# One core, a cross-attention and a mixture-of-experts layer: routing inside attention with a DRAM region per expert, 128-row tiles and adding scatters

## The diff under test

Routing moves into the steps of attention. For each pair of batches VectorE and GpSimd rank the eight logits, TensorE adds up how many rows came before in each expert, and the place that follows is final at once, since each expert has a region of 4,096 rows in DRAM. GpSimd scatters each pair's rows four times over (two batches, two choices) into these regions, with the row's home and its eight shares as nine more words behind the 256 values. The normalised rows are also stored, at home, in an accumulator in DRAM. VectorE alone picks for the last two pairs (`pick_alone`), and the last one is routed in the expert block. Then a table of tiles is made and the tail of each region is filled.

A tile has 128 rows, there are 63, and SyncE loads one with a plain transfer. The two halves of the second layer's weights stand side by side, so that one matmul of 512 columns serves both. Each tile's results are scaled by the share and scattered onto the accumulator with an adding transfer; GpSimd copies the row codes out of the tile early, and waits for each scatter to land before it issues the next. The end loads the accumulator alone, normalises, scales and adds the residual, with the rows of one partition standing together in DRAM.

```diff
-TS = 256
+TS = 128
 NT = (2 * B * S + E * (TS - 1)) // TS
...
+K = 2
+ROOM = 4096
+XROW = D + 1 + E
+SPARE = B * S
+PICK = 14
...
+def pick_experts(nc, dve, r, c, q):
+    dve.wait_ge(c["chain"], PICK // 2 * q + 6)
+    flat = r["order"][:].rearrange("p b e -> p (b e)").unsqueeze(1).to_broadcast([S, K, 2 * E])
+    nc.vector.tensor_tensor(r["pick"][:].rearrange("p k b e -> p k (b e)"), flat, r["which"][:],
+                            ALU.is_equal).then_inc(c["picked"], 2)
+def order_experts(nc, pool, r, c, q):
+    V, base = nc.gpsimd, PICK // 2 * q
+    chain = c["chain"]
+    above, level, part = r["above"][:], r["level"][:], r["part"][:]
+    V.tensor_tensor(r["gap"][:], r["logits"][:], r["most"][:].to_broadcast([S, 2, E]), ALU.subtract).then_inc(chain, 1)
+    pool.wait_ge(c["compared"], q + 2)
+    V.tensor_tensor(level, level, r["lower"][:].unsqueeze(1).to_broadcast([S, 2, E, E]), ALU.mult).then_inc(chain, 1)
+    pool.wait_ge(chain, base + 2)
+    V.tensor_tensor(above, above, level, ALU.add).then_inc(chain, 1)
+    pool.wait_ge(chain, base + 3)
+    V.tensor_tensor(above[:, :, :, 0:4], above[:, :, :, 0:4], above[:, :, :, 4:8], ALU.add).then_inc(chain, 1)
+    pool.wait_ge(chain, base + 4)
+    V.tensor_tensor(above[:, :, :, 0:2], above[:, :, :, 0:2], above[:, :, :, 2:4], ALU.add).then_inc(chain, 1)
+    pool.wait_ge(chain, base + 5)
+    V.tensor_tensor(r["order"][:].unsqueeze(3), above[:, :, :, 0:1], above[:, :, :, 1:2], ALU.add).then_inc(chain, 1)
...
+    pool.wait_ge(c["weighed"], q + 2)
+    V.tensor_tensor(r["kept"][:], r["weight"][:], r["both"][:], ALU.mult).then_inc(chain, 1)
...
+def spread_rows(nc, pool, r, c, xs, q, b, known, count):
+    V, base = nc.gpsimd, PICK // 2 * q
+    stage = r["stage"]
+    pool.wait_ge(c["shared"], q + 2)
+    reached(pool, c["spread"], 32 * q)
...
+    home = r["home"][:, b:b + 2, :] if isinstance(b, int) else r["home"][:, bass.ds(b, 2), :]
+    V.tensor_copy(stage[:, :, D:D + 1].bitcast(I32), home).then_inc(c["chain"], 2)
...
+    for n in range(2):
+        for k in range(K):
+            V.indirect_dma_start(xs, bass.IndirectOffsetOnAxis(ap=r["slot"][:, n, k:k + 1], axis=0),
+                                 stage[:, n, :], None).then_inc(c["spread"], 16)
...
+def pick_alone(nc, dve, r, c, q, base):
...
+    V.tensor_tensor(r["pick"][:].rearrange("p k b e -> p k (b e)"), flat, r["which"][:], ALU.is_equal).then_inc(lone, 1)
+    dve.wait_ge(lone, base + 6)
...
+def weigh(nc, act, r, c, q):
+    act.wait_ge(c["chain"], PICK // 2 * q + 1)
+    nc.scalar.activation(r["weight"][:], r["gap"][:], ACT.Exp).then_inc(c["weighed"], 2)
+def stage_rows(nc, act, r, c, X, q, b):
+    reached(act, c["spread"], 32 * q)
+    reached(act, c["rows_in"], 16 * q)
+    for n in range(2):
+        last = nc.scalar.activation(r["stage"][:, n, 0:D], X[:, b + n, :], ACT.Identity, scale=r["rstd2"][:, b + n, :],
+                                    bias=r["shift2"][:, b + n, :])
+    last.then_inc(c["staged"], 2)
...
+def store_rows(sp, r, c, acc, q, b):
+    homes = acc[0:B * S, :].rearrange("(s b) d -> b s d", b=B)
+    sp.wait_ge(c["staged"], q + 2)
+    for n in range(2):
+        sp.dma_start(homes[b + n], r["stage"][:, n, 0:D]).then_inc(c["rows_in"], 16)
...
+def read_ranks(nc, dve, r, c, q):
+    dve.wait_ge(c["ranked"], q + 2)
+    nc.vector.tensor_tensor(r["prod"][:], r["pick"][:].rearrange("p k b e -> p b k e"),
+                            r["ranks"][:, 0:2].unsqueeze(2).to_broadcast([S, 2, K, E]), ALU.mult).then_inc(c["prodded"], 2)
+    nc.vector.tensor_copy(r["run"][:], r["ranks"][0:1, 2, :]).then_inc(c["counted"], 2)
...
+def place_rows(nc, dve, r, c, q):
+    V = nc.vector
+    dve.wait_ge(c["prodded"], q + 2)
+    V.tensor_reduce(r["place"][:].unsqueeze(3), r["prod"][:], AX.X, ALU.add).then_inc(c["reduced"], 2)
+    dve.wait_ge(c["chain"], PICK // 2 * q + 11)
+    V.reciprocal(r["share"][:], r["sum"][:]).then_inc(c["shared"], 2)
+    dve.wait_ge(c["reduced"], q + 2)
+    reached(dve, c["spread"], 32 * q)
+    V.tensor_copy(r["slot"][:], r["place"][:]).then_inc(c["placed"], 2)
...
+def rank_rows(nc, pe, r, c, q):
+    MM, both, ranks = nc.tensor.matmul, r["both"], r["ranks"]
+    pe.wait_ge(c["chain"], PICK // 2 * q + 7)
+    reached(pe, c["counted"], q)
+    for n, last in ((0, "before"), (1, "before"), (2, "all")):
+        MM(ranks[:, n, :], r["one"][:], r["run"][:], start=True, stop=False)
+        if n > 0:
+            MM(ranks[:, n, :], r["all"][:], both[:, 0, :], start=False, stop=False)
+        done = MM(ranks[:, n, :], r[last][:], both[:, min(n, 1), :], start=False, stop=True)
+    done.then_inc(c["ranked"], 2)
...
+            if pick and (not isinstance(i, int) or i < B + 2):
+                if isinstance(i, int) and i == 6:
+                    pool.wait_ge(router_set, 2)
+                pool.wait_ge(most_out, i - 4)
+                order_experts(nc, pool, rt, rc, i - 6)
+            if spread:
+                spread_rows(nc, pool, rt, rc, xs, first_of(i), first_of(i), filled, 6)
...
+                here = not isinstance(i, int) or i < B + 2
+                if n == 0 and pick and here:
+                    compare_logits(nc, dve, rt, rc, i - 6)
+                if n == 9 and pick and here:
+                    pick_experts(nc, dve, rt, rc, i - 6)
+                if n == 9 and pick and not here:
+                    dve.wait_ge(most_out, i - 4)
+                    pick_alone(nc, dve, rt, rc, i - 6, 0)
+                if n == 11 and pick:
+                    read_ranks(nc, dve, rt, rc, i - 6)
+                if n == (2 if not isinstance(i, int) or i < B + 2 else 11) and spread:
+                    place_rows(nc, dve, rt, rc, first_of(i))
...
+                if n == SLOTS and pick:
+                    pe.wait_ge(a_top[14], i + 1 if later else min(i + 1, B))
+                    rank_rows(nc, pe, rt, rc, i - 6)
...
+    def fill_tails(eng, experts):
+        for e in experts:
+            at = eng.value_load(fill_row[0:1, e:e + 1], min_val=0, max_val=(E - 1) * ROOM + B * S)
...
+        store_rows(sp, r, c, acc, B - 2, B - 2)
+        sp.wait_ge(fill_known, 1)
+        fill_tails(sp, range(0, E // 2))
+        sp.wait_ge(tabled, 2)
+        sp.wait_ge(c["spread"], 32 * B)
+        sp.wait_ge(filled, 16 * (2 * E - 1))
...
+        def load(i, u):
+            at = sp.value_load(tile_row[0:1, i:i + 1] if isinstance(i, int) else tile_row[0:1, bass.ds(i, 1)],
+                               min_val=0, max_val=E * ROOM + (E - 2) * TS)
+            if not isinstance(i, int) or i >= 2:
+                sp.wait_ge(turned, i - 1)
+                sp.wait_ge(meta_set, i - 1)
+            sp.dma_start(xr[:, u, :], xs[bass.ds(at, P), :]).then_inc(rows_in[u], 16)
...
+                pool.wait_ge(norm_in, 32)
+                pool.wait_ge(rows_in[w], landed)
+                G.tensor_copy(code[:, w, :], xr[:, w, D:XROW]).then_inc(meta_set, 1)
+            if second:
+                made, stored = counted(i), counted(16 * (i - 1))
+                pool.wait_ge(norm_in, 32)
+                pool.wait_ge(y_scaled, made)
+                reached(pool, y_stored, stored)
+                G.tensor_copy(put_now[:], meta[:, w, 0:1].bitcast(U32)).then_inc(put_set, 1)
+                put = counted(i)
+                pool.wait_ge(norm_in, 32)
+                pool.wait_ge(put_set, put)
+                G.indirect_dma_start(acc, bass.IndirectOffsetOnAxis(ap=put_now[:], axis=0), ys[:, w, :], None,
+                                     compute_op=ALU.add).then_inc(y_stored, 16)
...
-                    for s in range(SUB):
-                        out = yb[w][s][:, 0:D]
-                        tok = slice(s * P, (s + 1) * P)
-                        MM(out, hh[:, w, f, tok], w2h[:, e2, f, :], start=(f == 0), stop=False)
-                        MM(out, hh[:, w, f, tok], w2l[:, e2, f, :], start=False, stop=False)
-                        last = MM(out, hl[:, w, f, tok], w2h[:, e2, f, :], start=False, stop=(f == FC - 1))
+                    both = yb[w][:].rearrange("p (k d) -> p k d", k=K)
+                    if f == 0:
+                        MM(both, hh[:, w, f, :], w2[:, e2, f, :, :], start=True, stop=False)
+                    last = MM(yb[w][:, 0:D], hl[:, w, f, :], w2[:, e2, f, 0, :], start=False, stop=False)
+                    if f > 0:
+                        last = MM(both, hh[:, w, f, :], w2[:, e2, f, :, :], start=False, stop=(f == FC - 1))
...
+        def fetch(q):
+            act.dma_start(flat[:, q, :], w2_rows[:, q * quarter:(q + 1) * quarter, :].rearrange("p b n -> p (b n)")).then_inc(w2_in, 16)
+        fetch(0)
+        stage_rows(nc, act, r, c, X, B - 2, B - 2)
+        weigh(nc, act, r, c, B - 2)
+        act.wait_ge(fill_known, 1)
+        fill_tails(act, range(E // 2, E))
+        for q in range(1, 4):
+            fetch(q)
...
+            if second:
+                act.wait_ge(held, i)
+                act.wait_ge(y_out, i)
```

(216 more changed lines are left out.)

705 lines of the change are left out of this document (222 added, 483 removed).

## The computation

```python
# x (32,112,256), ctx (32,375,256); 16 heads of 16; 8 experts of 256 -> 1024 -> 256, 2 per row; all float32
def attention(x, ctx, mask):
    xn = layernorm(x)
    q, k, v = heads(xn @ Wq.T + bq), heads(ctx @ Wk.T + bk), heads(ctx @ Wv.T + bv)
    scores = where(mask == 0, -1e10, einsum('bhqd,bhkd->bhqk', q, k) * 16 ** -0.5)
    return x + einsum('bhqk,bhkd->bhqd', softmax(scores), v) @ Wo.T + bo

def experts(x):
    h = layernorm(x).reshape(-1, 256)                    # 3,584 rows
    vals, idx = top_k(h @ router_w.T + router_b, 2)
    share = softmax(vals)
    out = zeros_like(h)
    for e in range(8):
        cw = sum(where(idx == e, share, 0), -1)          # 0 for a row that did not pick e
        y = gelu(h @ w1[e].T + b1[e]) @ w2[e].T + b2[e]
        out = out + y * cw[:, None]
    return x + layernorm2(out + h) * ln_w + ln_b
```

## Baseline

| what | value |
|---|---|
| median of 3 runs | 1215.72 us (1211.03 to 1217.63) |
| the profiled execution | 1213.23 us, span 1211.3 us |
| TensorE busy | 1014.7 us (84%) |
| VectorE busy | 855.1 us (71%) |
| ScalarE busy | 549.4 us (45%) |
| GpSimd busy | 431.8 us (36%) |
| DMA | 149.17 MB, mean 123 GB/s |
| mean granted TensorE clock | 0.937 of full speed |

### Its profile

How to read it: one execution, slowest core, us unless ns; L and a number is a source line. 1 busy time by engine, 2 the same in 40 slices (tenths; PEclk the granted TensorE clock), 3 DMA queues, 4 the chain that set the end, 5 groups by cost and what they waited for, 6 DMA issues and landing times. The chain is left out here.

```text
span 1211.3 us, 32661 instructions
## 1 busy us (share of the span) xinstructions
PE 1014.7 (84%) x10534; PEld 798.9 (66%) x10535; DVE 855.1 (71%) x2534; ACT 549.4 (45%) x1241; POOL 431.8 (36%) x428
## 2 busy tenths in 40 slices
PE   1589999999999999999999315999999999999371
PEld 1356666666766666666766214888888888888351
DVE  5687777778777877777786694666666666666268
ACT  1256666666666666666665102333333333333143
POOL 4332323232332323233230043344444444442165
PEclk9689999999999999999999656999999999999786
DMA  9644656565555555655552422111111111120494
GB/s 214 157 140 138 174 157 169 155 172 155 166 166 161 169 148 172 165 159 166 161 149 78 172 118 86 37 52 52 43 43 52 52 43 43 52 50 30 113 252 144
DMA packets 131273, 149.17 MB, mean 123 GB/s; under 512 B 37324, under 2 KB 117016, under 8 KB 130072
## 3 DMA queue, kind: packets, MB, share of 16 engines
q1 hardware_dynamic: 123992, 130.06, 38.8%
q0 software_dynamic: 6720, 18.36, 4.9%
q10 hardware_dynamic: 512, 0.12, 0.1%
HBM read 94.03 MB, written 54.35 MB: 122 GB/s over the span
## 5 line engine op out<-in xcount | busy, mean ns | idle before, releaser
L579 DVE CUSTOM_DVE_ANT_0 sa<-sa,mask_add 112x375 f32<-112x375 f32 x512 | 270.8, 569 | 33.6 <-PE sa L755 33.2
L423 ACT ACTIVATE pt<-sb 125x448 f32<-125x448 f32 x384 | 208.8, 545 | 122.8 <-PE sb L771 95.7
L1294 ACT ACTIVATE g<-hb,b 128x256 f32<-128x256 f32 x280 | 117.3, 470 | 269.2 <-PE hb L1258 269.2
L755 PE MATMUL sa<-stack 96*112 96x375 f16 x512 | 159.7, 345 | 45.7 <-DVE top L579 23.7
L1324 DVE CAST hh<-g 128x512 f16<-128x512 f32 x140 | 69.4, 496 | 122.6 <-ACT g L1294 122.6
L1256 PE MATMUL hb<-xt,w1h 128*128 128x256 f16 x560 | 153.7, 274 | 1.7 <-DVE xt L1317 1.7
L1257 PE MATMUL hb<-xt,w1h 128*128 128x256 f16 x560 | 153.7, 274 | 0.0
L1258 PE MATMUL hb<-xt,w1l 128*128 128x256 f16 x560 | 153.6, 274 | 0.0
L1270 PE MATMUL yb<-w2h,hh 128*128 x560 | 152.6, 273 | 0.0
L1272 PE MATMUL yb<-w2h,hl 128*128 x560 | 152.6, 273 | 0.0
L1271 PE MATMUL yb<-w2l,hh 128*128 x560 | 152.6, 273 | 0.0
(11 more groups left out here) (231 smaller groups left out, 2243.7 us busy)
## 6 DMA issues: line engine op xcount, KB each, us to landing
stack<-spill SPq DMA_DIRECT2D x192, 149.8 KB, 3.2
w_in<-in_w SPq DMA_DIRECT2D x32, 512.0 KB, 4.6
ct<-in_ctxT SPq DMA_DIRECT2D x32, 375.0 KB, 3.2
spill<-kh SPq DMA_DIRECT2D x64, 187.5 KB, 3.4
w_halves<-w_out SPq DMA_DIRECT2D x32, 256.0 KB, 3.3
spill<-qh SPq DMA_DIRECT2D x64, 112.0 KB, 2.5
y<-y SPq DMA_DIRECT2D x16, 448.0 KB, 11.8
spill<-kl SPq DMA_DIRECT2D x32, 187.5 KB, 3.5
```

What stands on the lines that cost most here:

```text
L423: nc.scalar.activation(pt[0:KC, n % RING, :], sbk[n % NS][0:KC, 0:HG * S], ACT.Exp, scale=SCORE_SCALE).then_inc(b_exp[n], 1)
L579: V.tensor_tensor_reduce(sa[h % NA][0:S, 0:T], sa[h % NA][0:S, 0:T], mask_add[:], 1.0, -3.0e38, ALU.add, ALU.max, top[:, u, h:h + 1]).then ...
L755: MM(sa[h % NA][0:S, 0:T], stack[0:96, u, h // 2, T + q:T + q + S], stack[0:96, u, h // 2, 0:T], start=True, stop=True).then_inc(a_scored[ ...
```

## Expected

TensorE was taken to bound the two long stages, attention and expert, with loose time in routing and combining. 1215.7 - 42 - 36 - 30 + 16 = 1124 us; likeliest 1130 us, 8 in 10 between 1090 and 1185.

## Measured

Run time went up by 6.7%.

The changed kernel took 1295.81 us (1294.34 to 1296.26, 4 runs) beside 1214.18 us for the kernel before: 1.067 times the time, 95% interval 1.0636 to 1.0703. It is slower by 82 us where 86 us less were forecast. The profiled execution's span is 1294.4 us, 83.1 us longer than the one before.

The account below looks back on a forecast made before the run.

Parts of the forecast that it names:

- The expert stage was to take 5.5 us a tile: Expert stage: 63 tiles of 128 rows for 35 of 256, at 5.5 us each, 346 us, minus 42 us.
- short matmuls hide their weight loads: Expert stage: matmuls of 112 columns with 128x128 weights start 0.05 us apart, their column rate, so loading weights adds no time.
- The case named against the forecast: Expert stage: serial adding scatters of 8 us instead of 3.6 set it at 504 us, kernel near 1280; slower 0.08.
- The 3.6 us set down for the kernel before: Scatters of the kernel before: time from issue to landing, with issue 1.07 us and landing 2.5 us.
- Between the stages 36 us were to go: Routing between attention and expert stage: about 30 short VectorE steps, four scatters, tails, one load; 25 us for 61.
- The combining was to lose 30 us: After the expert stage: a third of the bytes read, no weighted sum, normalisation stays; 54 us for 84.
- Attention was to pay 16 us: Attention: GpSimd's extra work fits; VectorE, TensorE and in-order waits on the ranks cost about 0.5 us a step, plus 16.

## Afterwards

### Why the prediction was wrong

The main cause of the outcome is a ring of waits between ScalarE and VectorE in the expert stage. The change gave ScalarE the scaling of each tile's results by the row's share and put it between the gelus of two tiles. The scaling waits for VectorE's last pass over the results; VectorE makes that pass behind the splits of the next tile, and those wait for that tile's gelus. One turn takes 8.0 us while GpSimd adds the bias and 7.0 us afterwards, where TensorE takes 6.3 us a tile once the ring is gone. The stage grew from 388.3 to 469.1 us, by 80.8 us; the other three stretches of the kernel add up to 2.3 us more. With the same scaling done one tile later, after the second pair of the next tile's gelus, the stage took 398.3 us, and the kernel 0.990 times the kernel before on the same chip, where the unaltered change took 1.055 times it on another chip (its stage there 472.1 us).

Point by point:

- The expert stage was to take 5.5 us a tile and 346 us in all, 42 us less, because TensorE bounds it. This step failed twice. It took for granted that TensorE stays the bound once the tile is halved, and summed each engine's work without following the order in which ScalarE and VectorE wait for each other: that cost 70.8 us, shown by the later scaling. And TensorE's own tile is 6.3 us even then (398.3 us for 63 tiles), not 5.5. By the trace, part of this is a register load of the next tile's expert in the middle of each tile of TensorE's program: it takes 0.31 us in the median, and the weight load behind it waits, 28.0 us in all, 0.44 us a tile. How much of that reaches the matmuls, and the rest of the difference, was not isolated.
- That short matmuls hide their weight loads was right: those of 128 columns start 0.055 us apart, those of 256 columns in the kernel before 0.11 us.
- The case named against the forecast was the adding scatter: at 8 us from issue to landing, the scatters, one behind the other, were to set the stage, with an end near 1280 us. That the kernel did end near there, at 1296 us, is a coincidence, as the mechanism was another. A scatter lands 3.8 us after its issue begins, not 8, and with scatters that only store the stage shrank by 11.5 us, to 457.6 us. The 3.6 us set down for the kernel before was misread, too: it adds the issue of 1.07 us to a landing of 2.5 us that already counts from the start of the issue, as the changed kernel's last scatter shows: its issue begins at 1234.55 us and takes at least 1.57 us, and the chain of waits has it landed 3.83 us after that beginning, at 1238.38 us.
- Between the stages 36 us were to go; 12 went, 60.1 to 48.5 us. The sum there held steps and transfers, but not what they wait for. VectorE stands still for 11.9 us, from 714.4 to 726.3 us, up to the join of all engines between attention and the expert block; at the join behind attention in the kernel before it waited 1.6 us. What holds the join was not isolated: GpSimd issues four scatters of the last pair but one there, up to 720.0 us. Behind it, two transfers share the DMA engines with 6 MB of the second layer's weights, requested at 736.2 us. The last scatter of the routing takes 9.3 us to land, and the first tile's rows, asked for at 746.7 us, are transposed at 756.0, while a row load takes 2.1 us in the median of the stage. DMA moved 388 GB/s from 740 to 760 us. No run took the weights out of these transfers' way, so that cause is read from the trace only.
- The combining was to lose 30 us and lost 16. The forecast left out that the last two adding scatters land one behind the other, 3.7 and 3.8 us in the chain after the last matmul, before the sums can be loaded.
- Attention was to pay 16 us and paid 30. Up to the last batch's output it is 26.4 us longer, 0.8 us for each of 32 steps where 0.5 was estimated. In its tail the last batch's normalisation waits 3.5 us for GpSimd's power, which stands behind four scatters in GpSimd's program. What lengthens the steps themselves was not tested and stays open.

VectorE's wait at the join (start, duration, instruction, then its idle time before and what ended it):

```profile
726.33 0.18 DVE L193 TENSOR_TENSOR r_gap<-r_logits,r_most 112x16 f32<-112x16 f32 x1 [11.93 <-PEq L1620]
```

Two waits for transfers behind it:

```profile
736.56 9.30 DMA xs<-r_stage,r_slot
...
749.17 11.78 DMA r_stage<-in_ln_w
```

These are lines of the chain of waits of the changed kernel: the first holds up the load of the first tile, the second, a load of the last normalisation's weights, holds GpSimd's first copy of row codes until 760.95 us.

GpSimd's additions lengthen the ring rather than make it: without them the stage took 440.8 us, 31.3 us less than with them, and VectorE's casts averaged 294 ns instead of 376 ns. The Trainium skill's page "SBUF — State Buffer", section "Who interferes with whom", says that VectorE in its two-port mode and GpSimd contend for a shared pair of ports, and that whichever comes first blocks the other for its whole instruction. This trace agrees that they slow each other: the same cast takes 282 to 726 ns with the additions and 282 to 457 ns without them. No run here shows that the block lasts for the whole instruction.

### What to carry to other kernels

When an operation moves to an engine that is half idle, follow whose result it waits for and what stands behind it in that engine's program: if the two engines then wait for each other once a tile, the length of that ring is the tile's time, however idle both are. Change the order before the work: letting the late operation trail by one more tile gained 70.8 us here with no work less. And when a tile is halved, its columns halve, but its register loads do not shrink: one on ScalarE takes 0.28 us in the kernel before and after.

### What the runs showed of the hardware

A register load on ScalarE takes 0.28 us and the register operation behind it 0.15 us, and neither counts as busy time: taking one load and two such operations out of every tile's chain shortened the stage by 43.1 us, 0.68 us a tile. An adding scatter of 128 rows of 256 float32 values landed 3.8 us after its issue began, 1.58 us of it the issue; one that stores landed after 2.4 us, 1.00 us of it the issue. TensorE's granted clock averaged 0.96 in the expert stage in which TensorE was busy for 405 of 470 us, and 1.00, the level of 2.4 GHz, in the one with the scaling moved, where it was busy for 387 of 399 us. The kernel before took 1214 us beside the first runs of the change and 1248 us in two later sets of runs, on two chips; why is not known.
